# Relational graph layers: gathers on GpSimd that wait for TensorE's count of finished relations

**Trace summary.** How to read it: one execution, slowest core, us unless ns; L and a number is a source line. 1 busy time by engine, 2 the same in 40 slices (tenths; PEclk the granted TensorE clock), 3 DMA queues, 4 the chain that set the end, 5 groups by cost and what they waited for, 6 DMA issues and landing times. The chain is left out here.

```text
span 3063.5 us, 63275 instructions
## 1 busy us (share of the span) xinstructions
PE 2495.9 (81%) x21713; PEld 1814.2 (59%) x21714; DVE 2202.0 (72%) x4727; ACT 1221.0 (40%) x2285; POOL 533.3 (17%) x936
## 2 busy tenths in 40 slices
PE   4999998999999967777677677787786777777797
PEld 2555555999999821111112366676673666776797
DVE  8999998655656579999998465566564655665645
ACT  2888886333333279999996200000012000000123
POOL 1111110000000010000000433433414334334100
PEclk9999999999999978888987787888787878887798
DMA  2333333110101041111112311111133111111340
GB/s 73 131 128 131 143 138 130 34 34 23 44 23 34 6 120 38 37 37 37 37 38 98 113 48 49 48 49 51 45 56 143 39 53 44 49 51 44 88 194 17
DMA packets 95193, 206.50 MB, mean 67 GB/s; under 512 B 21620, under 2 KB 61172, under 8 KB 94880
## 3 DMA queue, kind: packets, MB, share of 16 engines
q1 hardware_dynamic: 80544, 182.38, 17.0%
q0 software_dynamic: 14464, 21.44, 3.8%
HBM read 118.17 MB, written 84.76 MB: 66 GB/s over the span
## 5 line engine op out<-in xcount | busy, mean ns | idle before, releaser
L1804 PE MATMUL l_bank<-tab,mask 128*128 128x192 f16 x7600 | 796.4, 265 | 291.4 <-issue 280.4
L1804 PEld LDWEIGHTS l_bank<-tab,mask 128*128 128x128 f16 x7600 | 694.0, 105 | 389.8 <-issue 377.2
L1395 DVE TENSOR_SCALAR mask<-code 128x1600 int32<-128x1600 int32 x304 | 540.9, 1813 | 468.2 <-remote 393.3
L1776 POOL DMA_INDIRECT ggot<-table_dram,gidx x432 | 411.9, 953 | 148.5 <-issue 123.9
L1277 DVE SCALAR_TENSOR_TENSOR pr<-ex,cring 128x1568 f32<-128x1568 f32 x200 | 355.8, 1779 | 14.9 <-DMA cring<-c_dram 10.3
L1204 PE MATMUL score<-qa,ka 96*128 (+1 forms) x800 | 229.4, 386 | 146.4 <-DVE least L1270 130.0
L1204 PEld LDWEIGHTS score<-qa,ka 96*128 96x128 f16 x800 | 54.1, 103 | 380.8 <-DVE least L1270 185.3
L816 PE MATMUL sums<-onehots,ct 128*128 128x192 f16 x3125 | 265.9, 249 | 13.8 <-issue 5.3
L816 PEld LDWEIGHTS sums<-onehots,ct 128*128 128x128 f16 x3125 | 262.2, 99 | 17.3 <-issue 10.9
L816 PE MATMUL sums<-u,ct 128*128 128x192 f16 x3125 | 259.1, 246 | 0.0
L816 PEld LDWEIGHTS sums<-u,ct 128*128 128x128 f16 x3125 | 258.0, 98 | 0.0
(11 more groups left out here) (341 smaller groups left out, 2828.7 us busy)
## 6 DMA issues: line engine op xcount, KB each, us to landing
code<-code_dram SPq DMA_DIRECT2D x38, 800.0 KB, 4.3
code_dram<-flat SPq DMA_DIRECT2D x100, 200.0 KB, 1.9
ct_dram<-ct SPq DMA_DIRECT2D x25, 800.0 KB, 3.6
c_dram<-flat SPq DMA_DIRECT2D x25, 800.0 KB, 3.3
ct_again<-ct_dram SPq DMA_DIRECT2D x25, 800.0 KB, 16.8
cring<-c_dram SPq DMA_DIRECT2D x200, 98.0 KB, 1.9
table_dram<-tab SPq DMA_DIRECT2D x50, 384.0 KB, 2.3
flat<-code_dram SPq DMA_DIRECT2D x19, 800.0 KB, 4.3
```

The source lines that it names most:

```text
L1395: e.tensor_scalar(turned.rearrange("p (s q d) -> p s q d", q=NQ, d=DQ // 2), words.rearrange("p (q s d) -> p s q d", q=NQ, d=DQ // 2), abs ...
L1776: e.indirect_dma_start(ggot[:, k, j, :], None, table_dram[:, :], bass.IndirectOffsetOnAxis(ap=gidx[:, k, j:j + 1], axis=0)).then_inc(s_ggo ...
L1804: mm = e.matmul(acc[k][:, 0:2 * D], mask[:, r % MR, s, :], tab[:, s, r, :], start=(r == 0 and s == 0), stop=(r == R - 1 and s == NT - 1))
```

**Old kernel.**

| what | value |
|---|---|
| time, median of 3 runs | 3051.39 us (3047.96 to 3053.4) |
| span of the profiled execution | 3063.5 us |
| dense tiles, first layer | 1719.3 to about 2279 us |
| dense tiles, second layer | about 2329 to 2887 us |
| busy over the span: PE, DVE, ACT, POOL | 2495.9, 2202.0, 1221.0, 533.3 us |
| dense relation matmuls (L1804), 7600 | idle before them 291.4 us, of it "issue" 280.4 |
| relation masks (L1395), 304 of 1813 ns | idle before them 468.2 us, of it "remote" 393.3 |
| gathers (L1776), 432 of 953 ns | 411.9 us busy |

**Computes.**

```python
for l in range(L):                      # L = 2, R = 8 relations, B = 8 blocks of S = 12
    xb = h.reshape(N, B, S)
    transformed = jnp.einsum('nbi,rbio->rnbo', xb, weights[l]).reshape(R, N, D)
    msg = transformed[etype, src] * edge_norm
    agg = jax.ops.segment_sum(msg, dst, num_segments=N)
    h_new = agg + h @ loop_w[l] + bias[l]
    h = jax.nn.relu(h_new) if l < L - 1 else h_new
```

**Patch.** GpSimd waits, before each of the twelve gathers of a group, until TensorE has finished a given relation. With g the gathered tile and k the group's buffer, group number 3g + k goes out during dense tile 3g + k: two gathers behind every second relation, one behind the others. A wait of VectorE in tile 1, for the irregular edges' products, is left out; the wait on `s_free` in the same place is for a later relation of TensorE. Number and sizes of gathers, masks and matmuls stay as they are.

```diff
@@ -1773,6 +1773,9 @@
                                 e.wait_ge(s_gidx[k], g + 1 if k < SLOTS - 1 else e.snap(m))
                                 e.reg_add(m, m, 1 if k == SLOTS - 1 else 0)
                                 for j in range(GG):
+                                    products_done = (g * SLOTS + k) * R + j * R // GG
+                                    if products_done:
+                                        e.wait_ge(s_free, MR + products_done)
                                     e.indirect_dma_start(ggot[:, k, j, :], None, table_dram[:, :],
                                                          bass.IndirectOffsetOnAxis(ap=gidx[:, k, j:j + 1], axis=0)
                                                          ).then_inc(s_ggot[k][g // EARLY], 16)
@@ -1927,8 +1930,6 @@
                                     if t or r >= MR:
                                         masked(t, r)
                                     if t == 1 and r >= MR:
-                                        if r == MR:
-                                            e.wait_ge(s_used, n + 1)
                                         rest_added(r - MR)
                                     if r == MR and t > 1:
                                         summed(t - 1)
```

**Forecast.** TensorE's relation products, stalling while GpSimd gathers, were taken to bound the kernel where the change acts. Saving 36 x 4.8 = about 170 us, plus a few from first tiles' bursts, gave 2870 us, range 2690 to 3020.

**Outcome.** Run time went down by 12.3%.

| what | before | after |
|---|---|---|
| time, median of 4 runs each | 3049.68 us | 2674.3 us |
| ratio after to before, 95% interval | | 0.877 (0.8757 to 0.8782) |
| span of the profiled execution | 3063.5 us | 2672.5 us |
| dense tiles, first layer | 1719.3 to 2279.5 us | 1721.8 to 2084.0 us |
| idle of TensorE before dense matmuls, "issue" | 280.4 us | 29.7 us |

A forecast was written before the change was run, and what follows sets the result against it.

The forecast's parts named there:

- TensorE bounds these layers, and its stalls come from the gathers: Dense tiles: TensorE's relation products bound the kernel and stall while GpSimd gathers, some 9.4 us lost per group.
- The stalls come from a stock of work already supplied that runs out: TensorE in dense tiles: gathers hold up its supply, and it runs dry once a stock of about 6 us is used.
- The gathers hold up TensorE's instruction packets: TensorE's instruction queue: gathers delay its 16 KB packets of about 1 us each, so instructions come late.
- What is left after the change: Dense tiles after: TensorE still dry two or three times per tile, some 2.6 us each, 5 us instead of 9.4.
- The loss to be had: TensorE's dry time beside the gathers: 36 groups x 9.4 us, about 340 us in all.
- the first tile of a layer, with three groups in one go: First tiles' bursts of three groups: a few us more gained, beyond the about 170 us.
- The strongest way to a slower end: Stock not refilled between relations: eight dry spells of 2.6 us, 21 us per group, about 3460 us; slower given 0.10.
- The left-out wait of VectorE: VectorE's wait removed by the change: it costs nothing now.

**Why the direction was right, and the size was not.**

The main cause: back-to-back gathers starved TensorE, and short pauses between them stopped that. In the kernel before, twelve indirect DMAs started 1.25 us apart; TensorE ran on for 6.3 us (71 matmuls), then did 16 matmuls in 10.8 us (a dry stretch), until 3.3 us after the last gather's start. After the change the gathers come in threes with 0.8 us of pause, TensorE does a tile's 200 matmuls in one block of 16.7 us or in a few with short waits, and 375 us are gone. With GpSimd paused for some 0.8 us after every third gather by a memset that knows nothing of TensorE, the kernel took 0.8797 of the time before, against 0.877 for the change itself.

- **TensorE bounds these layers, and its stalls come from the gathers.** The prediction read that from one tile's timeline. Right: TensorE's "issue" idle before the dense matmuls fell from 280.4 to 29.7 us and their busy time from 796.4 to 652.5, together the 395 us that these layers became shorter. VectorE's wait before the masks fell from 393.3 to 40.5 us without any edit to the masks.
- **The stalls come from a stock of work already supplied that runs out.** Right as far as it can be seen: with matmuls of twice the columns TensorE ran dry after about 84 of them and 13.8 us, not after 6.3 us.
- **The gathers hold up TensorE's instruction packets.** The prediction took this for the reason, and the trace of the kernel before speaks against it. In dense tiles 2 to 19 of the first layer the instruction queue moved 30 packets before and 30 after, one for about 127 matmuls with their loads. In 20 of the 32 dry stretches of the kernel before, none of them moved, and TensorE recovered all the same: from 1955 to 1975.9 us there was no packet of any instruction queue, and TensorE came out of its dry stretch at 1967.74 and did 66 matmuls in one go. So these did not wait for a packet. The Trainium skill, in "Runtime: NRT & Kernel Launch", section "Instruction fetch mechanics", says that instructions come in blocks of 16 KiB on a DMA queue that the sequencer drives itself, and that TensorE's store holds 2048. The packet size agrees (142 packets carry 2.33 MB, 16.4 KB each); how much the store holds no run here shows. What the gathers keep from TensorE stays open. The forecast of a faster kernel did not hang on it, as any stock that pauses refill gives one.
- **What is left after the change** is the step that failed. The prediction took the twelve gathers to stay nearly back to back (15 us of work in an 18 us tile), five in a row before TensorE runs dry, and then 3.3 us from the last gather's start to recovery, as at the end of a full burst. So it kept two or three dry stretches of 2.6 us in each tile, and gave back only half of the loss: 2870 us, where 2674.3 were measured, below its range. In fact three go out in a row, which takes 3.75 us and does not empty a stock of 6.3 us, and a next gather 2.1 us after the third leaves time enough to refill it. The measured scale of that distance: 1.25 us, starved; 1.42, starved (a tile of 29.6 us); 1.92, about a third of the loss gone (25.5 us); 2.08 and 2.07 to 2.10, nearly nothing left; 2.45 to 2.54, 2677 us, much the same. With six gathers in a row, tied to TensorE's count all the same, a tile's two bursts still ended in 2.4 and 3.4 us dry, and the ratio was only 0.938. The step would have been about right for bursts of six, though TensorE was back 2.3 us after the last gather there, not 3.3; it was wrong for threes. Its sums are loose as well: five gathers and 3.3 us less 6.3 make 2.0 us from first to last start and not 2.6, and 9.4 less 5 leaves 4.4 per group and not 4.8; that does not make up for the miss.
- **The loss to be had** was put at 36 groups of twelve gathers x 9.4 = 340 us, and 395 us came back. The dry stretch itself was right, 9.6 us on average of the 30 tiles with one group. Two terms were short. The granted clock was left out: behind each dry stretch TensorE worked at 0.50 for 2 us or more, which cost 2.0 us on average, some 59 us in these 30 tiles. And the first tile of a layer, with three groups in one go, was named and not sized: 62.8 us before (1719.3 to 1782.1), 21.3 after (1721.8 to 1743.1), so 41 us in the first layer, 13 to 14 per group and not 9.4.
- **The strongest way to a slower end**, a stock that does not refill between relations, did not come about; in the tile shown TensorE had no dry stretch at all.
- **The left-out wait of VectorE** costs and brings nothing, as forecast: left out alone it gave a ratio of 1.0005 (0.9995 to 1.0014).

**What to carry to other kernels.**

Where a long run of short matmuls stands still for "issue" some microseconds after GpSimd has begun to issue indirect DMAs back to back, put the two timelines side by side before looking at data waits: the loss follows the gathers with a lag. Break the gathers into short runs with pauses, and size both from the trace; here threes with a start-to-start distance of 2.1 us were enough and 1.42 us was not, and it did not matter what made the pause. A wait on the consumer's own progress is a good way to make it, but only if what it lets go at once is over before the consumer runs dry: three gathers were (3.75 us, where TensorE ran on for 6.3), six were not. A queue that looks like the culprit is checked in the stretch itself: here the instruction queue moved nothing in most of the dry stretches.

**What the runs showed of the hardware that was not expected.**

- The refill needs very little time: a start-to-start distance of about 2.1 us instead of 1.25 between one pair of gathers in three was the difference between 16.7 us and 27.6 us for a dense tile.
- The same small copy and wait on GpSimd delayed the next gather by 0.17 us with a constant's wait, and by 0.67 us in the loop with a register's: gathers 1.42 and 1.92 us apart.
- A stand of TensorE of 10.8 us was followed by 2 us at a granted clock of 0.50, others by 4 us, so a starved stretch costs more than its own length: 2.0 us more on average here.
- Of 32 dry stretches of TensorE beside back-to-back gathers, 20 began and ended without a packet of TensorE's instruction queue.
